# Moving the last attention division into the routing stage, and summing expert outputs in the output tensor

## The chip, the cores and the metric

The kernel runs on one core of one Trainium2 chip. The metric is the device time of one execution in microseconds (us). A core has five engines that run their own instruction streams and meet through semaphores: TensorE (PE; its weight loads are listed as PEld), VectorE (DVE), ScalarE (ACT), GpSimd (POOL) and SyncE (SP). SP issues nearly all transfers here; POOL issues those that add to memory or scatter by index.

## The reference

Two transformer blocks in float32 over T = 4096 rows (2 batches of S = 2048) of D = 256 columns, 16 heads of DK = 16.

```python
x = x + attn1(layernorm(x))              # relative-position attention, 16 heads
# second block, on f = layernorm(x), with its own residual added on top of x:
qkv = layernorm(f)*g1 + b1 @ w_qkv + b_qkv
o   = softmax(q k^T / 4) v               # "plain" attention, 16 heads
f2  = f + o @ w_o + b_o
h   = layernorm(f2)*g2 + b2
top-2 of 8 experts by h @ gate_w + gate_b, softmax over the two
out = x + f2 + sum over the two experts of weight * (relu(h W1 + b1) W2 + b2)
```

## The kernel before

Five stages follow each other, each a block of instruction streams that begins and ends with all engines meeting; behind each block SP clears the block's semaphores, one by one, and the engines meet again.

1. `rel_projection` and `rel_attention`: the first attention.
2. `middle_stage`: output projection of the first attention, residual (written to `acc_rows`, as x), layer norms (`f_rows`), and q, k, v of the second attention.
3. `plain_attention` (from L162): 32 head steps t (2 batches of 16 heads), one after another. PE scores, DVE takes row maxima from PSUM, ACT takes exponentials, PE weighs the values. A head's unnormalised output and, in one extra row, its denominators end in `ob`, which holds four heads (U = 4). Every fourth head the four are divided: SP writes the denominators to DRAM (L290), reads them back spread over 128 partitions (L293), DVE inverts them (L393), SP writes the reciprocals (L295) and reads them back broadcast (L298) into `recb`; then POOL multiplies `ob` by `recb` into `done` (L362) and SP stores `done` into `ot_rows` (L308). Up to the seventh group this happens while the next heads run. The last group (batch 1, heads 12 to 15) is divided after the last head, in the functions `spread_reciprocals`, `invert` and `store_o` called at the stage's end, with the multiplication on DVE (L424).
4. `load_small` (L1545) loads eight small vectors and weights in a block of its own, issued by SP at L1555, and waits for all. Then `route_stage` (L1843): eight groups g of G = 512 rows; groups 0 to 3 are batch 0, groups 4 to 7 batch 1. SP loads `ot` (L1925, a group's columns of `ot_rows`) and `res` (L1926, its rows of `f_rows`) into two buffers each. PE's `project(g)` multiplies by `w_o`, beginning with the bias (L1989, L1994); DVE's `residual(g)` adds `res`, and computes the layer norm's moments; POOL's `add_f2(g)` adds the result onto `acc_rows`; DVE's `normalise(g)` writes the rows into `pay`; PE's `logits(g)` transposes them (L2019) and multiplies by the gate; DVE's `choose`, `weights` and `places` find the two experts and the row's place in the sorted table, with PE's `ranks` in between; POOL's `scatter(g)` writes the rows there. PE's order is: transpose of `b1r`, project(0), then for each g project(g+1), ranks(g-1), logits(g). DVE's order is: constants, then for each g residual(g), choose(g-1), normalise(g), weights(g-1), places(g-1), and at the end a table of expert blocks.
5. `expert_stage` (L2243): 29 blocks of 384 sorted rows. PE is the busy engine; POOL adds each finished block's rows into `acc_rows` by index (L2326), three scatters a block. When the last has landed, SP copies `acc_rows` (its first T rows) into `out` with one transfer (L2314) and waits for it.

`acc_rows` has T + 384 rows; the rows behind T take the sums of padding rows. Waits are written by hand throughout; there is no planner.

Of the kernel before, what the change touches and what calls it, by code (L numbers as in the profile page):

```python
# [9 lines left out]
ALU = mybir.AluOpType  # L10
# [151 lines left out]
def plain_attention(nc, ident, sel, qd, kd, vd, den_d, rec_d, ot_rows):  # L162
# [19 lines left out]
    with ExitStack() as ctx:  # L182
# [21 lines left out]
        den = sb("den", [P, U * S // P])  # L204
        rec = sb("rec", [P, U * S // P])
        recb = sb("recb", [P, U, G])
        ob = sb("ob", [P, U, G])
        done = sb("done", [P, U, G])
# [9 lines left out]
        s_fm, s_nf = sem("s_fm"), sem("s_nf")  # L218
# [44 lines left out]
        def _(sp):  # L263
# [55 lines left out]
            for it in range(HEADS // U):  # L319
                for p in range(U):  # L320
                    t = U * it + p
                    if t + lead < HEADS:
                        load_stacks(t + lead, p + lead)
                    if p == 0:
                        spread_reciprocals(t, it)
                    if t + 1 < HEADS:
                        send_m(t + 1, p + 1)
                    if p == 0:
                        store_o(t, it)
            for k in range(U):  # L330
# [35 lines left out]
        def _(dve):  # L366
# [57 lines left out]
            dve.tensor_tensor(out=done[:, :, :], in0=ob[:, :, :], in1=recb[:, :, :], op=ALU.mult  # L424
                              ).then_inc(s_ml.h, 1)
# [1119 lines left out]
def load_small(nc, name, pairs, adds=()):  # L1545

    with ExitStack() as ctx:
        s_ld, s_add = sems = [ctx.enter_context(nc.semaphore(n)) for n in (name + "_ld", name + "_add")]
        ctx.callback(clear_semaphores, nc, sems)
        blk = ctx.enter_context(nc.Block())  # L1550
        @blk.sync
        def _(sp):
            with nc.allow_non_contiguous_dma(reason="small vectors, once"):
                for dst, src in pairs:
                    sp.dma_start(dst, src).then_inc(s_ld, 16)  # L1555
            sp.wait_ge(s_ld, 16 * len(pairs))

        @blk.vector
        def _(dve):
            if adds:  # L1560
                dve.wait_ge(s_ld, 16 * len(pairs))
                for out, a, b in adds:
                    dve.tensor_tensor(out=out, in0=a, in1=b, op=ALU.add).then_inc(s_add, 1)
                dve.wait_ge(s_add, len(adds))


# [276 lines left out]
def route_stage(nc, A, ot_rows, f_rows, acc, xs, wo, bo, ident, gate, gain, gb, b1_t, onehot, tab):  # L1843
# [8 lines left out]
    with ExitStack() as ctx:  # L1852
# [12 lines left out]
        res, f2 = (sb(n, [P, 2, TPG, D]) for n in ("res", "f2"))  # L1865
        pay = sb("pay", [P, NPAY, TPG, XW])
        ot, hT = sb("ot", [P, 2, CH, G]), sb("hT", [P, 2, CH, G])
# [26 lines left out]
        b1r = sb("b1r", [NE * FC, P])  # L1894
# [17 lines left out]
        s_b, s_bt, s_b1, s_tab, s_ps = (sem(n) for n in ("s_b", "s_bt", "s_b1", "s_tab", "s_ps"))  # L1912
# [6 lines left out]
        def _(sp):  # L1919
            sp.dma_start(b1r[:, :], A["ffn_b1"].rearrange("e (f p) -> (e f) p", p=P)).then_inc(s_b, 16)  # L1920
# [20 lines left out]
        def _(pool):  # L1941
# [23 lines left out]
            for g in range(NG):  # L1965
                if g >= 1:
                    add_f2(g - 1)
                if g >= 2:
                    scatter(g - 2)
# [9 lines left out]
        def _(pe):  # L1979
            def project(g):  # L1980
                q = g % 2
                pe.wait_ge(s_ot[q], 16 * (g // 2 + 1))
# [48 lines left out]
            pe.wait_ge(s_b, 16)  # L2031
# [34 lines left out]
        def _(dve):  # L2066
# [33 lines left out]
            def residual(g):  # L2100
                q = g % 2
                dve.wait_ge(s_ld[q], 16 * (g // 2 + 1))
                if g >= 2:
                    dve.wait_ge(s_ad[q], 16 * (g // 2))
# [124 lines left out]
            for g in range(NG):  # L2229
                residual(g)  # L2230
                if g >= 1:
# [11 lines left out]
def expert_stage(nc, A, xs, acc, out, ident, gain, b1_t, onehot, tab):  # L2243
# [9 lines left out]
    with ExitStack() as ctx:  # L2253
# [33 lines left out]
        s_pick, s_wt, s_yb, s_y, s_out = (sem(n) for n in ("s_pick", "s_wt", "s_yb", "s_y", "s_out"))  # L2287
# [4 lines left out]
        def _(sp):  # L2292
# [21 lines left out]
            sp.dma_start(out, acc[0:T, :]).then_inc(s_out, 16)  # L2314
            sp.wait_ge(s_out, 16)
# [218 lines left out]
def program(nc, A, out):  # L2534
# [10 lines left out]
    acc = dram("acc_rows", (T + BT, D))  # L2545
# [6 lines left out]
    with ExitStack() as top:  # L2552
# [18 lines left out]
        plain_attention(nc, ident, sel, q2, kl2, v_rows, den_d, rec_d, ot_rows)  # L2571


        with ExitStack() as three:
# [4 lines left out]
            with ExitStack() as st:  # L2579
# [4 lines left out]
                load_small(nc, "l3", [(bo[:, :], bcast_rows(A["ffn_b_o"])),  # L2584
                                      (wo[:, :, :], A["ffn_w_o"].rearrange("(c p) n -> p c n", p=P)),
                                      (gate[:, :, :], A["ffn_gate_w"].rearrange("(c p) e -> p c e", p=P)),
                                      (gb[:, :], bcast_rows(A["ffn_gate_b"]))]
                           + [(gain[:, k, c:c + 1], column(A[n], c)) for c in range(CH)
                              for k, n in enumerate(("ffn_ln2_g", "ffn_ln2_b"))])
# [25 lines left out]
```

## Time and profile before

| what | value |
|---|---|
| time, median of 3 runs (range) | 4359.0 us (4358.93 to 4363.57) |
| span of the profiled execution, first to last instruction | 4340.7 us |
| median less span (the profiled execution's own time is not listed apart) | 18.3 us |
| PE busy | 3962.5 us, 91% |
| DVE busy | 3486.0 us, 80% |
| ACT busy | 2981.4 us, 69% |
| POOL busy | 1446.1 us, 33% |
| granted TensorE clock, mean | 0.951 of 2.4 GHz |

The busy shares are means over stages; the page's row of 40 slices shows PE at 9 tenths in most slices and lower in slices 18, 19, 33 and 34 and at the end, where stages change. A time of an engine's row is its start on the span; an instruction's length stands beside it.

### The profile page before, as it was taken

To read this page: it belongs to the slowest core of one execution; us is meant where nothing else is said; L and a number is where in the kernel's file an instruction comes from. 1 tells how busy PE (TensorE), PEld (TensorE's weight loads), DVE (VectorE), ACT (ScalarE), POOL (GpSimd) and SP (SyncE) were. 2 spreads that over 40 slices of the span, in tenths; PEclk is the share of its full clock that TensorE was granted. 3 is DMA by queue.
4 is the path that set the end of the run, shared out by engine and by line. 5 is a ranking of instruction groups with operands and counts; after the bars stand their busy time and mean duration, and the time that the engine had idled before them with its cause. 6 is when DMAs were issued, how large, how long until landed. Compare 5 with 4: busy or idle time off the path is not lost. (4 is left out here: it accounts for less than half of the span.)

```text
span 4340.7 us, 77253 instructions
## 1 busy us (share of the span) xinstructions
PE 3962.5 (91%) x26592; PEld 2108.1 (49%) x26592; DVE 3486.0 (80%) x6304; ACT 2981.4 (69%) x5821; POOL 1446.1 (33%) x1405
## 2 busy tenths in 40 slices
PE   8699999999999999996799999999999996599997
PEld 5355555555455555544433333333333333499997
DVE  6788888888888888835688898888888872477775
ACT  4078888888788878881148888888888883266664
POOL 0356666666666666641100000000000001522232
PEclk9599999999999999998879999999999997699998
DMA  8566666666676667635652323223323303676664
GB/s 312 152 160 171 165 171 165 170 165 170 159 172 165 170 160 172 164 81 188 201 99 31 53 38 47 44 40 46 50 36 48 43 7 89 172 218 172 170 179 110
DMA packets 486195, 556.39 MB, mean 128 GB/s; under 512 B 60260, under 2 KB 426836, under 8 KB 476524
## 3 DMA queue, kind: packets, MB, share of 16 engines
q1 hardware_dynamic: 465980, 526.94, 49.1%
q0 software_dynamic: 19824, 24.52, 3.4%
q8 instruction: 211, 3.46, 0.4%
q14 instruction: 180, 1.47, 0.1%
HBM read 347.67 MB, written 206.76 MB: 128 GB/s over the span
## 5 line engine op out<-in xcount | busy, mean ns | idle before, releaser
L371 DVE TENSOR_REDUCE pa_pm<-pa_psA 128x2 f32<-128x1024 f32 x1024 | 1207.9, 1219 | 134.9 <-PE pa_psA L460 134.8
L1098 ACT ACTIVATE ra_p<-ra_psS 128x512 f32<-128x512 f32 x2048 | 1082.0, 606 | 315.1 <-PE ra_psS L1175 223.8
L434 ACT ACTIVATE pa_p<-pa_psS 128x512 f32<-128x512 f32 x2048 | 1063.5, 604 | 247.4 <-PE pa_psS L486 243.1
L1009 DVE TENSOR_REDUCE ra_pm<-ra_psA 128x1 f32<-128x896 f32 x1024 | 1112.7, 1087 | 147.6 <-PE ra_psA L1133 132.7
L486 PE MATMUL pa_psS<-pa_qs,pa_zs 50*128 50x512 f32 x2048 | 793.2, 464 | 77.6 <-ACT pa_p L434 64.2
L460 PE MATMUL pa_psA<-pa_zs,pa_qs 48*128 48x512 f32 x2048 | 796.7, 472 | 38.0 <-DMA pa_zs<-k_halves 17.8
L1133 PE MATMUL ra_psA<-ra_zs,ra_qs 48*128 48x512 f32 x2048 | 729.9, 450 | 19.1 <-DVE ra_pm L1011 8.4
L1175 PE MATMUL ra_psS<-ra_qs,ra_zs 50*128 50x512 f32 (+3 forms) x2176 | 699.6, 406 | 28.4 <-ACT ra_p L1098 17.9
L486 PEld LDWEIGHTS pa_psS<-pa_qs,pa_zs 50*128 50x128 f32 x2048 | 342.2, 185 | 626.0 <-ACT pa_p L434 607.0
L1206 PE MATMUL ra_psO<-ra_p,ra_vs 128*32 128x512 f32 (+3 forms) x6400 | 551.0, 449 | 0.0
L1175 PEld LDWEIGHTS ra_psS<-ra_qs,ra_zs 50*128 50x128 f32 x2176 | 350.4, 186 | 409.0 <-ACT ra_p L1098 318.4
L497 PE MATMUL pa_psO<-pa_p,pa_vs 128*32 128x512 f32 x4096 | 547.2, 606 | 0.0
L460 PEld LDWEIGHTS pa_psA<-pa_zs,pa_qs 48*128 48x128 f32 x2048 | 346.6, 189 | 207.4 <-DVE pa_pm L371 160.0
L1133 PEld LDWEIGHTS ra_psA<-ra_zs,ra_qs 48*128 48x128 f32 x2048 | 321.8, 191 | 133.0 <-DVE ra_pm L1011 70.3
L344 POOL COPY pa_vs<-pa_vall 128x256 f32<-128x256 f32 x32 | 12.7, 399 | 1055.4 <-PE pa_psO L497 1024.6
L949 POOL TENSOR_TENSOR ra_blk<-ra_blk 128x508 f32<-128x508 f32 x128 | 162.8, 1272 | 413.2 <-DMA ra_blk<-window_rows 392.1
L2355 PE MATMUL mo_psH<-mo_hp,mo_w_parts 128*128 128x384 f32 x1392 | 284.0, 340 | 5.9 <-DVE mo_w_parts L2441 5.9
L2369 PE MATMUL mo_psY<-mo_w_parts,mo_hid_parts 128*128 128x256 f32 x2088 | 283.6, 281 | 0.4 <-DVE mo_hid_parts L2511 0.4
L2326 POOL DMA_INDIRECT acc_rows<-mo_y,mo_ids x87 | 154.5, 1775 | 386.5 <-DVE mo_y L2496 368.8
L2369 PEld LDWEIGHTS mo_psY<-mo_w_parts,mo_hid_parts 128*128 128x128 f32 x2088 | 271.9, 189 | 4.8 <-DVE mo_hid_parts L2511 1.0
L1206 PEld LDWEIGHTS ra_psO<-ra_p,ra_vs 128*32 128x32 f32 x6400 | 192.9, 109 | 121.1 <-ACT ra_p L1098 64.0
L1104 ACT ACTIVATE ra_sw<-ra_sw,ra_nm 128x256 f32<-128x256 f32 x512 | 243.8, 530 | 0.0
(247 smaller groups left out, 4947.2 us busy)
## 6 DMA issues: line engine op xcount, KB each, us to landing
relative_rows<-ra_rst SPq DMA_DIRECT2D x128, 512.0 KB, 3.9
ra_blk<-window_rows SPq DMA_DIRECT2D x128, 512.0 KB
mo_w_raw<-ffn_W SPq DMA_DIRECT2D x58, 1024.0 KB, 5.4
ra_zs<-k_halves SPq DMA_DIRECT2D x192, 248.0 KB, 7.1
ra_dl<-relative_rows SPq DMA_DIRECT2D x128, 256.0 KB, 4.7
window_rows<-ra_pc SPq DMA_DIRECT2D x128, 256.0 KB
pa_qs<-q_halves SPq DMA_DIRECT2D x192, 128.0 KB, 6.2
pa_zs<-k_halves SPq DMA_DIRECT2D x192, 128.0 KB, 6.8
```

What stands on the lines that cost most here:

```text
L371: dve.reduce_max(pm[:, par, 2 * a:2 * a + 2], psA[w][:, :, :], AX.X).then_inc(s_am.h, 1)
L434: act.activation(pr[:, i % NPR, :], psS[:, slot(i), :], ACT.Exp).then_inc(s_ex.h, 1)
L460: last = pe.matmul(psA[w][:, half, :], qs[0:PR, k % U, i * P:(i + 1) * P], zs[0:PR, k % U, e * G:(e + 1) * G], start=True, stop=True)
L486: pe.matmul(psS[:, slot(i), :], zs[at:at + PR + NP2, p % U, z * P:(z + 1) * P], qs[at:at + PR + NP2, p % U, c * G:(c + 1) * G], start=True ...
L497: last = pe.matmul(psO[32 * m:32 * m + 32, :], vs[:, p % 2, 4 * (k % 4) + m, :], pr[:, (4 * k + m) % NPR, :], start=k % 4 == 0, stop=k % 4 ...
L1009: dve.reduce_max(pm[:, q, i, 2 * left:2 * left + 1], psA[w][:, lo:lo + 2 * G - P], AX.X).then_inc(s_far.h, 1)
L1098: act.activation(dst, psS[:, slot(i), :], ACT.Exp if kind == "E" else ACT.Copy).then_inc(s_cp.h, 1)
L1133: last = pe.matmul(psA[w][:, half * G:(half + 1) * G], qs[0:PR, q, i * P:(i + 1) * P], zs[0:PR, q, at:at + G], start=True, stop=True)
L1175: last = pe.matmul(dst[:, lo:hi], zs[at:at + PR + NP2, q, z * P:(z + 1) * P], qs[at:at + PR + NP2, q, c * G + lo:c * G + hi], start=True, ...
L1206: last = pe.matmul(psO[32 * m:32 * m + 32, lo:hi], v[:, z, :], pr[:, (4 * k + m) % NPR, lo:hi], start=n == 0, stop=n == 3, tile_position=( ...
L2355: last = pe.matmul(psH[:, u % 3, 0:BT], w1[:, q, x, c, f * P:(f + 1) * P], hp[:, q, z, c, :], start=c == 0 and m == 0, stop=c == CH - 1 an ...
L2369: last = pe.matmul(psY[:, j, 0:D], hid[:, x, u % NHID, j * P:(j + 1) * P], w2[:, q, z, f, :], start=f == 0 and m == 0, stop=f == FC - 1 an ...
```

## The change

The denominators, `ob`, `recb` and `done` become buffers that live through stages 3 and 4 (`last`). `plain_attention` ends when DVE has copied the last head into `ob`; the last division runs in `route_stage`: SP's denominator write, read, reciprocal write and broadcast read come first in SP's stream, DVE's reciprocal stands behind residual(0), POOL's multiplication behind add_f2(0), and SP's four stores of `done` stand ahead of the loads of group 3. Groups 0 to 3 need none of that result; SP waits for the stores before it loads group 4. `load_small` is gone: its loads and `b1r` are issued in `plain_attention` behind the sends of heads 1 to 3 (`ahead`), and the loads of routing's groups 0 and 1 behind those of heads 29 and 30. `acc_rows` is gone too: its place is taken by the output tensor, now T + 384 rows, of which the host returns the first T; the last copy L2314 goes. Core of the diff:

```diff
 plain_attention, SP:
+                    if t in ahead:
+                        if t >= HEADS - U:
+                            s_ob.wait(sp, 64 * (1 + NH // U))
+                        for dst, src in ahead[t]:
+                            sp.dma_start(dst, src).then_inc(s_ahead.h, 16)
+            s_ahead.wait(sp, 16 * sum(len(pairs) for pairs in ahead.values()))
...
-            spread_reciprocals(HEADS, HEADS // U)
-            store_o(HEADS, HEADS // U)
-            s_ob.wait(sp, 64 * (HEADS // U + 1))
+            s_ob.wait(sp, 64 * (HEADS // U))
 plain_attention, DVE, behind the last keep_head:
-            invert(HEADS // U)
-            s_rr.wait(dve, 64 * (HEADS // U + 1))
-            s_ob.wait(dve, 64 * (HEADS // U))
-            dve.tensor_tensor(out=done, in0=ob, in1=recb, op=ALU.mult).then_inc(s_ml.h, 1)
+            s_nf.wait(dve, HEADS + 1)
 route_stage, SP:
-            sp.dma_start(b1r[:, :], A["ffn_b1"]...).then_inc(s_b, 16)
-            for g in range(NG):
+            sp.dma_start(den_d.rearrange("u (c q) -> c u q", c=4), ob[DK:P:32, :, :]).then_inc(s_dw, 16)
+            sp.wait_ge(s_dw, 16)
+            sp.dma_start(den4[:, :], den_d...).then_inc(s_dr, 16)
+            sp.wait_ge(s_rec, 1)
+            sp.dma_start(rec_d..., rec4[:, :]).then_inc(s_rw, 16)
+            sp.wait_ge(s_rw, 16)
+            for c in range(4):
+                sp.dma_start(recb[32 * c:32 * c + DK, :, :], ...rec_d...).then_inc(s_rr, 16)
+            for g in range(2, NG):
                 q = g % 2
-                if g >= 2:
-                    sp.wait_ge(s_yo, 2 * (g - 1))
+                if g == 3:
+                    sp.wait_ge(s_ml, 1)
+                    for c in range(4):
+                        sp.dma_start(ot_rows[...], done[32 * c:32 * c + DK, :, :]).then_inc(s_ob, 16)
+                sp.wait_ge(s_yo, 2 * (g - 1))
+                if g == NG // 2:
+                    sp.wait_ge(s_ob, 64)
                 sp.dma_start(ot[:, q, :, :], ov[g]).then_inc(s_ot[q], 16)
                 sp.dma_start(res[:, q, :, :], rv[g]).then_inc(s_ld[q], 16)
-                if g == 1:
+                if g == 3:
                     (the two writes of padding rows)
 route_stage, POOL, behind add_f2(0):
+                if g == 1:
+                    pool.wait_ge(s_rr, 64)
+                    pool.tensor_tensor(out=done, in0=ob, in1=recb, op=ALU.mult).then_inc(s_ml, 1)
 route_stage, DVE, behind residual(0):
+                if g == 0:
+                    dve.wait_ge(s_dr, 16)
+                    dve.reciprocal(rec4[:, :], den4[:, :]).then_inc(s_rec, 1)
 expert_stage, SP:
-            sp.dma_start(out, acc[0:T, :]).then_inc(s_out, 16)
-            sp.wait_ge(s_out, 16)
 program:
-        plain_attention(...)
-                load_small(nc, "l3", [...])
+                ahead = {1: small[0:3], 2: small[3:6], 3: small[6:9]}
+                ahead.update({HEADS - 3 + g: [(ot2[:, g, :, :], ov[g]), (res2[:, g, :, :], rv[g])] for g in range(2)})
+                plain_attention(..., last, ahead)
 kernel:
-    out = nc.dram_tensor("out", (T, D), ...)
+    out = nc.dram_tensor("out", (T + BT, D), ...)
-    return r.results[0]["out"].reshape(NB, S, D)
+    return r.results[0]["out"][0:T].reshape(NB, S, D)
```

PE's and DVE's waits for groups 0 and 1 and for `b1r` go as well, since the stage before ends only when those loads have landed.

## Rows read from the trace of the kernel before

**Rows 1.** The page's first line.

```profile
span 4340.7 us, 77253 instructions
```

**Rows 2.** Timeline at attention's end: start us, length us, engine, line, operation, count.

```profile
3617.81 0.69 DVE L389 COPY pa_ob<-pa_psA 128x512 f32<-128x512 f32 x1 [32.79 <-PE pa_psA L473]
...
3624.04 0.55 DVE L393 RECIPROCAL pa_rec<-pa_den 128x64 f32<-128x64 f32 x1 [5.54 <-DMA pa_den<-denominators]
...
3626.10 1.73 SPq L298 DMA_DIRECT2D pa_recb<-reciprocals  x4
3632.61 2.29 DVE L424 TENSOR_TENSOR pa_done<-pa_ob,pa_recb 128x2048 f32<-128x2048 f32 x1 [8.02 <-DMA pa_recb<-reciprocals]
3634.93 2.69 SPq L308 DMA_DIRECT2D ot_rows<-pa_done  x4
3643.14 0.36 SPq L1555 DMA_DIRECT2D bo<-ffn_b_o  x1
```

**Rows 3.** Waits of SP's queue, 3610 to 3800 us: total us, times, longest us.

```profile
SPq L182 <- DMA ot_rows<-pa_done: 3.1, 1, 3.1
```

**Rows 4.** Timeline at routing's beginning.

```profile
3649.48 0.57 SPq L1920 DMA_DIRECT2D ro_b1r<-ffn_b  x1
...
3649.95 0.42 DVE L2080 TENSOR_TENSOR ro_boh<-bo,ro_boh 128x256 fp32r<-128x256 f32 x1
...
3650.10 0.58 SPq L1925 DMA_DIRECT2D ro_ot<-ot_rows  x1
...
3654.66 1.22 PE L1989 MATMUL ro_psY<-ro_boh,ro_share 128*128 128x512 f32 x2 [2.28 <-DMA ro_ot<-ot_rows]
```

**Rows 5.** Stretches: busy us of PE, PEld, DVE, ACT, POOL; granted clock; DMA share; GB/s.

```profile
3621.00:3622.00 1.00, 0.00 (x0) 0.00 (x0) 0.00 (x0) 0.00 (x0) 0.00 (x0) 0.50 0.05 16
3658.00:3659.00 1.00, 1.00 (x6) 0.88 (x5) 0.13 (x1) 0.00 (x0) 0.00 (x0) 0.97 1.08 386
```

**Rows 6.** Waits of SP's queue during heads 0 to 3, 2260 to 2420 us.

```profile
SPq L275 <- PE pa_psO L497: 33.0, 4, 9.1
```

**Rows 7.** The same stretches' view for the last two heads.

```profile
3520.00:3618.00 98.00, 89.04 (x518) 29.70 (x510) 38.24 (x39) 77.61 (x150) 0.40 (x1) 1.00 0.01 1
```

**Rows 8.** Timeline of routing's groups 0 and 1, on DVE and PE.

```profile
3663.84 0.17 DVE L2120 TENSOR_SCALAR ro_ve<-ro_moments 128x4 f32<-128x4 f32 x1
...
3671.43 1.20 PE L1989 MATMUL ro_psY<-ro_boh,ro_share 128*128 128x512 f32 x2
...
3672.93 0.17 DVE L2146 TENSOR_TENSOR ro_dif<-ro_top 128x4 f32<-128x4 f32 x1
...
3673.78 1.38 DVE L2130 TENSOR_SCALAR ro_pay<-ro_f,ro_mean,ro_rs 128x256 f32<-128x256 f32 x4
...
3678.71 1.07 PE L2019 MATMUL ro_psT<-ident,ro_pay 128*128 128x128 f32 x8
...
3683.36 1.20 PE L1989 MATMUL ro_psY<-ro_boh,ro_share 128*128 128x512 f32 x2
```

**Rows 9.** The division's products, by tile: ns min/median/max, first and last start.

```profile
L362 POOL TENSOR_TENSOR pa_done<-pa_ob,pa_recb x8: 4560/4572/4582, 2254.3 to 3474.6; 128x2048 f32<-128x2048 f32 x8
```

**Rows 10.** Line L98 alone (DVE, both inputs in SBUF), and the timeline around one.

```profile
L98 DVE TENSOR_TENSOR mid_moments<-mid_stats x48: 149/158/2316, 1993.1 to 2125.4; 128x4 f32<-128x4 f32 x48
...
2061.47 2.35 POOL L1678 TENSOR_TENSOR mid_rb<-mid_res,mid_bo 128x1024 f32<-128x1024 f32 x1 [16.38 <-DMA mid_res<-attn_x]
2061.60 2.39 DVE L98 TENSOR_TENSOR mid_moments<-mid_stats 128x4 f32<-128x4 f32 x3
```

**Rows 11.** Timeline at the kernel's end, and that line's time to landing.

```profile
4323.49 0.62 SPq L2314 DMA_DIRECT2D out<-acc_rows  x1
...
DMA to landing us min/median/max: 14.9/14.9/14.9
```

**Rows 12.** One expert block's first scatter, and the landing times of L2326.

```profile
4126.02 1.91 POOL L2326 DMA_INDIRECT acc_rows<-mo_y,mo_ids  x1 [11.53 <-DVE mo_y L2496]
...
DMA to landing us min/median/max: 3.7/4.7/5.9
```

More of the change, by code:

```diff
@@ L159, in body_turns, with plain_attention @@
     return out
-def plain_attention(nc, ident, sel, qd, kd, vd, den_d, rec_d, ot_rows):
+def plain_attention(nc, ident, sel, qd, kd, vd, den_d, rec_d, ot_rows, last, ahead):
     body = body_turns()
@@ L203, in plain_attention @@
         mrow = sb("mrow", [NT, NP2, P], F32R)
[L204 to L208, printed above, removed]
+        ob, den, rec, recb, done = last
         psA = [ps(f"psA{n}", [P, 2, G]) for n in range(2)]
@@ L1543, in _ @@
                         transposed(g + 1)
[L1545 to L1564, printed above, removed]
 def middle_stage(nc, A, ident, ot_rows, x1_rows, f_rows, q2, kl2, v_rows):
@@ L1840, with route_stage @@
 PARTS = ((0, 0), (0, 1), (1, 0))
-def route_stage(nc, A, ot_rows, f_rows, acc, xs, wo, bo, ident, gate, gain, gb, b1_t, onehot, tab):
+def route_stage(nc, ot_rows, f_rows, acc, xs, wo, bo, ident, gate, gain, gb, b1r, ot, res, last, den_d, rec_d, b1_t, onehot,
+                tab):
     TT = T // P
@@ L1863, in sem @@
             return sems[-1]
-        res, f2 = (sb(n, [P, 2, TPG, D]) for n in ("res", "f2"))
+        f2 = sb("f2", [P, 2, TPG, D])
+        ob, den4, rec4, recb, done = last
         pay = sb("pay", [P, NPAY, TPG, XW])
-        ot, hT = sb("ot", [P, 2, CH, G]), sb("hT", [P, 2, CH, G])
+        hT = sb("hT", [P, 2, CH, G])
         stats = sb("stats", [P, 2, TPG, 6])
@@ L1967, in _ @@
                     add_f2(g - 1)
+                if g == 1:
+                    pool.wait_ge(s_rr, 64)
+                    pool.tensor_tensor(out=done[:, :, :], in0=ob[:, :, :], in1=recb[:, :, :], op=ALU.mult
+                                       ).then_inc(s_ml, 1)
                 if g >= 2:
@@ L2240, in _, with expert_stage @@
             table()
-def expert_stage(nc, A, xs, acc, out, ident, gain, b1_t, onehot, tab):
+def expert_stage(nc, A, xs, acc, ident, gain, b1_t, onehot, tab):
     NU = NBLK * FC
@@ L2531, in _, with program @@
             finish(NBLK - 1)
-def program(nc, A, out):
+def program(nc, A, acc):
     def dram(name, shape, dt=F32):
@@ L2583, in program @@
                 gb = sb(st, "gate_bias", [P, NE])
[L2584 to L2589, printed above, removed]
@@ L2590, in program @@
-                route_stage(nc, A, ot_rows, f_rows, acc, xs, wo, bo, ident, gate, gain, gb, b1_t, onehot, tab)
-            expert_stage(nc, A, xs, acc, out, ident, gain, b1_t, onehot, tab)
+                b1r = sb(st, "b1_rows", [NE * FC, P])
+                ot2, res2 = sb(st, "ot2", [P, 2, CH, G]), sb(st, "res2", [P, 2, TPG, D])
+                last = [sb(st, n, shape) for n, shape in (
+                    ("ob4", [P, U, G]), ("den4", [P, U * S // P]), ("rec4", [P, U * S // P]), ("recb4", [P, U, G]),
+                    ("done4", [P, U, G]))]
@@ new lines, in program @@
+                small = [(bo[:, :], bcast_rows(A["ffn_b_o"])),
+                         (wo[:, :, :], A["ffn_w_o"].rearrange("(c p) n -> p c n", p=P)),
+                         (gate[:, :, :], A["ffn_gate_w"].rearrange("(c p) e -> p c e", p=P)),
+                         (gb[:, :], bcast_rows(A["ffn_gate_b"])),
+                         (b1r[:, :], A["ffn_b1"].rearrange("e (f p) -> (e f) p", p=P))]
+                small += [(gain[:, k, c:c + 1], column(A[n], c)) for c in range(CH)
+                          for k, n in enumerate(("ffn_ln2_g", "ffn_ln2_b"))]
@@ new lines, in program @@
+                ov = ot_rows.rearrange("(c p) (g t) -> g p c t", p=P, t=G)
+                rv = f_rows.rearrange("(g j p) c -> g p j c", p=P, j=TPG)
+                ahead = {1: small[0:3], 2: small[3:6], 3: small[6:9]}
+                ahead.update({HEADS - 3 + g: [(ot2[:, g, :, :], ov[g]), (res2[:, g, :, :], rv[g])] for g in range(2)})
+                plain_attention(nc, ident, sel, q2, kl2, v_rows, den_d, rec_d, ot_rows, last, ahead)
+                route_stage(nc, ot_rows, f_rows, acc, xs, wo, bo, ident, gate, gain, gb, b1r, ot2, res2, last, den_d,
+                            rec_d, b1_t, onehot, tab)
@@ L2594 @@
+            expert_stage(nc, A, xs, acc, ident, gain, b1_t, onehot, tab)
 def kernel(**inputs):
```

30 lines of the change are left out of this document (17 added, 13 removed).

## The prediction

> **What bounds the kernel now.** I read the page first: PE is busy in most of the span [rows 1], so a change that touches only stage borders can save only time in which PE has nothing to do. The timeline at attention's end shows such a time. DVE copies the last head at 3617.81 for 0.69, so at 3618.50 the attention itself is done; then come the reciprocal, the broadcast read, a multiplication of 2.29 and four stores, one waiting for the other, and the next block's first instruction stands at 3643.14 [rows 2]. The timeline at routing's beginning goes on: first instruction at 3649.48, first projection on PE at 3654.66, which waited for its load `ot` [rows 4]. So 36.2 us pass between the last head and the first projection. The second such time is the end: SP issues the copy into `out` at 4323.49 and it lands 14.9 us later [rows 11]. Both lie wholly on the path: nothing else runs beside them.
>
> **The change part by part.**
>
> *The border of the two stages.* Before, SP's stores take 2.69 from 3634.93 [rows 2] and their landing is waited for another 3.1 [rows 3], so the block's work ends at 3640.72. From there to 3643.14 are 2.42 us: engines meet, 32 semaphores are cleared, engines meet again. After the change this border starts when DVE's copy is seen. The reader can take 0.03 us for that, as between the multiplication's end (3634.90) and the first store (3634.93) [rows 2]. There is one semaphore more, at most 2.42/32 = 0.08 us. Routing begins at 3618.50 + 0.03 + 2.42 + 0.08 = 3621.03, where it began at 3649.48: 28.45 us earlier, the division's chain and the small loads' block both gone from here.
>
> *The first projection.* It waited for `ot`, 5.18 us behind routing's start. Now `ot`, `res`, `b1r` and the weights have landed before; what is left is DVE's preparation of the bias, which ends at 3649.95 + 0.42 = 3650.37, 0.89 behind the start [rows 4]. With 0.05 for the hand-over PE starts at 3621.97 instead of 3654.66: **32.7 us earlier**, the four loads of groups 0 and 1 included. At that time the granted clock is already down at its 1.2 GHz level (0.50 at 3621 to 3622, after PE's last work at attention's end), as it was before; under work it was back near 2.4 GHz at 3658 to 3659 [rows 5]. I leave the first projection's length as it was.
>
> *The loads moved into the heads.* Nine small loads stand behind the sends of heads 1 to 3, three at each, at under half a microsecond of SP's time apiece (0.36 for the first [rows 2]). SP then waits for heads anyway: 33.0 us in four waits, the longest 9.1 [rows 6]; against 1.5 us that costs nothing, and without the cover it would delay a head's loads by those 1.5 us three times, 4.5 us at most. The four loads of 512 KB behind heads 29 and 30 meet a transfer queue at 0.01 of its share over the last two heads [rows 7], and no head is left to load. Nothing is waited for at the end, since even the second pair goes out before head 31 begins.
>
> *The division's new place.* I follow it from routing's start. Its denominators are written and read back while DVE works on group 0. The reciprocal stands behind residual(0), whose last instruction ended at 3664.01 [rows 8]; 32.7 earlier is 3631.3. It takes 0.55 and delays normalise(0) behind it on DVE by about that. From its end to the broadcast reads 1.51 passed, the four issues took 1.73, and the product could start 6.51 behind the first of them [rows 2]: reads issued at 3633.4 to 3635.1, product ready to start at 3639.9.
>
> *SP behind these waits.* The loads of group 2, which before went out as soon as a buffer was free, now stand behind the broadcast reads: at 3635.1. They take between 4.56 (group 0's, from issue to use [rows 4]) and 6.51 (the broadcast reads themselves, which run just ahead of them on the same queue), so `ot` lands at 3639.7 to 3641.6. PE wants it for project(2), at 3671.43 before [rows 8], now 3638.7, with the reciprocal's delay 3639.2. It is late by 0.5 to 2.4; I take 1.5, near the middle, because the reads ahead are small but unfinished. PE is filled with project, ranks and logits one behind the other here, so the loss stays.
>
> *POOL.* The product takes 4.57 there [rows 9] where DVE took 2.29: 3639.9 to 3644.5. Behind it on POOL stand add_f2(1), which nobody waits for until group 3's residual, and scatter(0). That needs the ranks which PE finishes just before the transposes of group 1, at 3678.71 before [rows 8], 3647.5 now (with the 1.5). Three microseconds of room: hidden.
>
> *DVE beside POOL's product.* Two rows disagree. The product itself ran eight times beside DVE's maxima from PSUM within 4560 to 4582 ns [rows 9], as if neither saw the other. But line L98, additions of 4 elements with both inputs in SBUF, has a median of 158 ns and a longest of 2316, and that one began beside an addition on POOL of 2.35 and ended when it did [rows 10]. The first such DVE instruction in the product's time is L2146, 3672.93 before, 3640.7 now; it then waits for 3644.5, 3.8 us. The Trainium skill (SBUF — State Buffer, "Who interferes with whom") says that a DVE instruction with two SBUF inputs and a GpSimd instruction that reads SBUF exclude each other for the whole instruction. By that rule the stall is there; by the maxima's row alone it is not, and the two sums lie at most 0.7 us apart. I take the stall, as in rows 10. What is late next: normalise(1), which ended at 3673.78 + 1.38 = 3675.16 before, 2.23 behind L2146's start, now at 3646.7; PE's transposes behind it are due at those 3647.5 [rows 8]. Hidden by 0.8 if `ot` is 1.5 late; if `ot` is in time the stall costs 0.7 in its place. With nothing beside it, it would cost its 3.8.
>
> *SP once more.* Group 3's loads stand behind the product and the stores: 3644.5 + 2.7 = 3647.2, landing at 3651.8 to 3653.7. project(3) was at 3683.36 [rows 8], now due at 3652.2: late by 0 to 1.5, I take 0.3. Group 4 waits for the stores to land, 3.1 behind their last issue, and is wanted two groups later: nothing. The two padding writes move from group 1 to group 3 and are needed at routing's end.
>
> *Clearing.* Routing clears 43 semaphores instead of 37: 0 to 6 x 0.08 = 0.45, I take 0.4.
>
> *The end.* Without the copy SP goes on at 4323.49 to what followed its landing: **14.9 us less** [rows 11]. The sums themselves go to another tensor by the same instructions.
>
> *Sum:* 32.7 - 1.5 - 0.3 - 0.4 + 14.9 = **45.4 us**. The span falls from 4340.7 [rows 1] to 4295.3. The profiled execution's own time is not shown; the median 4359.0 lies 18.3 above the span, and I keep that: **4313.6 us**, a gain of 1.04%. About 0.2%, 8.7 us, can be told from no change.
>
> **The rivals.**
>
> *Routing gives back more.* SP's stream is now a chain of five waits ahead of the groups' loads. Against a large loss: only groups 2 and 3 are near. At the upper bounds `ot(2)` costs 2.4, `ot(3)` 1.5, the stall 3.8 if it finds no cover, clearing 0.45; and PE's shorter or longer rests move the clock's falls within routing, which I bound by one more projection at 1.2 GHz, half of the 5.9 us that project(0) took before. Together 11 us lost instead of 2.2: 4322. Chance 0.18.
>
> *More is won.* The clock had fallen less than 1.5 us before the new first projection. If it is still up, the 3.3 us of PE work up to 3658 halve, and loads at their lower bound give 1.3 back: 4311 or a little less, 4308 with a better phase later. Chance 0.08.
>
> *The border stays hidden or the copy's time returns.* If the last scatters' landing or something else outside the span grows with the output (9% more rows), or if the border holds waits that I don't see, half the sum is lost: 4336. Rows 2 and 11 speak against it, since PE rests and the transfers are the only work. Chance 0.02.
>
> *Slower.* The sums go to the tensor that is the kernel's output. If adding there lands later than in `acc_rows`, each of 29 blocks can wait: a block's first scatter waits for the landing of the block before. Now POOL rests 11.53 per block for DVE, while a landing ends 4.7 from its issue, 2.8 behind the instruction's 1.91 [rows 12], so 8.7 are spare; to undo 45 us, 28 blocks must lose 1.6 each: a landing of 4.7 + 8.7 + 1.6 = 15.0 us decides, and 16.0 would give 4359.0 + 28 = 4387. Against it: the copy wrote the same tensor in 14.9 for all 4 MB [rows 11]. Chance 0.03.
>
> **How the numbers follow.** Forecast 0.68, more won 0.08, more given back 0.18, half 0.02, slower 0.03; the last 0.01 lies in between, as no change. The forecast's own range is 4309 to 4318. The range for 8 in 10 reaches into both neighbours, 4305 to 4326. Faster by over 0.2% are the first three and the half: 0.96; same 0.01; slower 0.03.
>
> **What would show it.** In the changed kernel's profile: the last copy into `ob` and the first projection some 4.2 us apart at the median clock of 0.5; project(2) ended by a wait for `ot`, 0.5 to 2.4 us; L2146 some 4 us long or late beside POOL's product; group 2's loads issued some 14 us behind routing's start; no copy behind the last scatter. I am wrong if attention's heads grow, if routing from its first projection to its end grows by more than 5 us, or if POOL's rest ahead of a block's first scatter leaves its 11.5 us.

## The result, and the profile after

The changed kernel took 4328.9 us (median of 4 runs, 4313.75 to 4336.2) beside 4360.9 us for the kernel before (4 runs, 4358.9 to 4363.6): ratio 0.9923, 95% interval 0.9904 to 0.9942. It is faster, as forecast, by 32.0 us instead of 45.4, and lies 2.9 us above the range's end of 4326. The profiled run took 4336.2 us on a span of 4334.5, so 1.7 us lie around a span, not the 18.3 that the prediction kept.

First the border of attention and routing in the profile after, in the timeline (start us, length us, engine, line, operation; in brackets the idle time ahead and what ended it).

```profile
3647.96 0.69 DVE L390 COPY ob<-pa_psA 128x512 f32<-128x512 f32 x1 [32.80 <-PE pa_psA L470]
...
3651.27 0.59 SPq L1898 DMA_DIRECT2D denominators<-ob  x1
3651.31 0.34 PE L2029 MATMUL ro_psL<-ident,b_rows 64*128 64x64 f32 x1 [3.41 <-PEq L68]
...
3651.72 0.42 DVE L2077 TENSOR_TENSOR ro_boh<-bo,ro_boh 128x256 fp32r<-128x256 f32 x1
3652.20 1.22 PE L1987 MATMUL ro_psY<-ro_boh,ro_share 128*128 128x512 f32 x2 [0.56 <-DVE ro_boh L2077]
```

The copy ends at 3648.65 and the first projection starts at 3652.20: 3.55 us, where it was 36.16 [rows 2, 4]; 3.47 was forecast. But the whole stretch stands 30 us later on the span than in the profile of before, so something ahead of it grew by that much, in code that the change doesn't touch.

Then routing. The timeline of SP, POOL, DVE and PE around the two projections that came late:

```profile
3660.58 1.50 POOL L1938 DMA_DIRECT2D out<-ro_f  x1 [7.74 <-DVE ro_f L2104]
...
3662.49 0.55 DVE L2230 RECIPROCAL rec<-den 128x64 f32<-128x64 f32 x1
...
3663.07 0.33 SPq L1902 DMA_DIRECT2D reciprocals<-rec  x1
...
3667.17 1.73 SPq L1905 DMA_DIRECT2D recb<-reciprocals  x4
3668.95 0.43 SPq L1918 DMA_DIRECT2D ot<-ot_rows  x1
...
3673.63 0.19 DVE L2165 TENSOR_TENSOR ro_pay<-ro_whot 128x32 f32<-128x32 f32 x1
3673.82 4.51 POOL L1963 TENSOR_TENSOR done<-ob,recb 128x2048 f32<-128x2048 f32 x1 [11.74 <-DMA recb<-reciprocals]
...
3675.11 1.22 PE L1987 MATMUL ro_psY<-ro_boh,ro_share 128*128 128x512 f32 x2 [5.91 <-DMA ot<-ot_rows]
...
3681.25 3.16 SPq L1918 DMA_DIRECT2D ot<-ot_rows  x1
...
3682.32 0.19 DVE L2172 TENSOR_TENSOR ro_rk<-ro_psR,ro_base 128x32 f32<-128x32 f32 x1 [8.49 <-PE ro_psR L2005]
...
3690.08 1.22 PE L1987 MATMUL ro_psY<-ro_boh,ro_share 128*128 128x512 f32 x2 [2.88 <-DMA ot<-ot_rows]
```

project(2) waited 5.91 us for its `ot` and project(3) 2.88; before, neither waited [rows 8]. SP issued group 2's load at 3668.95, behind the broadcast reads, and these only when the reciprocals' write had landed, 3.77 us after its issue had ended. POOL's product began at 3673.82, when DVE had just finished `weights` and had nothing to do until 3682.32.

Last the end: the last scatter in the timeline; then what SP's queue waited for from 4316 us on (total us, times, longest us); then the drain, the instruction with which POOL's part of the block ends (length in ns three times, then its start), first in the changed kernel and then in the kernel before.

```profile
4325.01 1.56 POOL L2324 DMA_INDIRECT out<-mo_y,mo_ids  x1 [0.30 <-issue]
```

```profile
SPq L2253 <- DMA out<-mo_y,mo_ids: 14.6, 1, 14.6
SPq L2253 <- PEq L2253: 3.6, 1, 3.6
```

```profile
L2253 POOLq DRAIN  x1: 10362/10362/10362, 4322.0 to 4322.0; - x1
```

```profile
L2253 POOLq DRAIN  x1: 10377/10377/10377, 4316.7 to 4316.7; - x1
```

There is no copy any more. SP sees the scatters landed at 4328.8, and then waits 3.6 us more for the other engines: POOL's drain runs from 4322.0 to 4332.4. Before, the drain had the same length (4316.7 to 4327.1) and was over while the copy [rows 11] ran.

**Stages.** So that the untouched parts can be set apart, this table cuts each profile at the same instructions: the first projection of the middle stage, the first score matmul of plain attention, the end of the last copy into `ob`, the first matmul with `w_o` in routing (1.0 us behind the projection's start), and the starts of the first and the last expert matmul into `mo_psH`. Times in us; "cut" kernels leave out the first attention (below).

| kernel | before the middle stage | middle | plain attention | border | routing | experts | tail |
|---|---|---|---|---|---|---|---|
| before, 4 profiles | 1985.6, 1995.7, 1999.9, 1992.2 | 173.5 to 175.7 | 1456.8 to 1466.4 | 36.7 to 37.2 | 148.5 to 149.4 | 505.9 to 506.9 | 29.4 |
| changed, 4 profiles | 2015.2, 1999.0, 2006.0, 1996.9 | 176.4 to 177.7 | 1456.5 to 1456.9 | 4.6 | 156.3 to 157.5 | 506.2 to 506.7 | 17.9 to 18.1 |
| before_cut | 137.5 | 173.6 | 1456.8 | 37.1 | 147.1 | 515.0 | 29.6 |
| copy_only_cut | 136.9 | 177.0 | 1456.7 | 36.7 | 148.0 | 515.7 | 18.4 |
| division_only_cut | 137.3 | 177.6 | 1456.8 | 4.5 | 155.4 | 513.5 | 29.8 |
| after_cut | 136.9 | 178.2 | 1456.9 | 4.6 | 154.7 | 512.2 | 18.5 |
| loads_first | 1997.5 | 176.3 | 1458.0 | 4.6 | 152.3 | 506.3 | 18.2 |
| loads_first_cut | 137.1 | 174.5 | 1464.6 | 4.6 | 152.0 | 515.4 | 18.7 |
| reciprocal_first_cut | 135.6 | 174.4 | 1457.2 | 4.6 | 148.5 | 516.1 | 18.6 |
| early_cut | 137.6 | 175.0 | 1464.2 | 4.6 | 148.2 | 512.3 | 18.8 |
| early | 2005.4 | 176.1 | 1457.1 | 4.6 | 148.6 | 507.2 | 18.1 |
| wait_landing_cut | 136.1 | 172.9 | 1456.8 | 4.6 | 158.3 | 514.0 | 20.0 |

By the means of four profiles, what the change touches moves by -32.3 us at the border, +7.8 in routing and -11.4 in the tail, together -35.9 us; the ranges of the four are at most 1.2 us wide. The stretch before the middle stage, which the change doesn't touch, differs by up to 18 us between profiles of one and the same kernel, and plain attention by up to 10.

### The profile page after: what moved, and what is told of

It reads as the page before. It is cut to its first block and busy times, and to the rows that moved or that the text cites. A ratio compares the mean times of both kernels' runs of the same rounds, so it can differ in the third digit from the quotient of the medians.

```text
span 4334.5 us, 77229 instructions
## 1 busy us (share of the span) xinstructions
PE 3979.1 (92%) x26592; PEld 2115.1 (49%) x26592; DVE 3485.6 (80%) x6303; ACT 2983.3 (69%) x5821; POOL 1450.1 (33%) x1406
## 5 line engine op out<-in xcount | busy, mean ns | idle before, releaser
L457 PE MATMUL pa_psA<-pa_zs,pa_qs 48*128 48x512 f32 x2048 | 796.0, 472 | 38.4 <-DMA pa_zs<-k_halves 18.2
L2324 POOL DMA_INDIRECT out<-mo_y,mo_ids x87 | 154.8, 1779 | 386.1 <-DVE mo_y L2494 368.4
```

What stands on the lines that cost most here:

```text
L457: last = pe.matmul(psA[w][:, half, :], qs[0:PR, k % U, i * P:(i + 1) * P], zs[0:PR, k % U, e * G:(e + 1) * G], start=True, stop=True)
```

## The experiments

Theory A: the change is worth those 35.9 us, and what is left is the spread of untouched stages, the first attention above all. Theory B: the change slows the first attention itself. The smaller questions: why routing grew, and why the end gave 11.4 instead of 14.9.

**The change taken apart, without the first attention.** The cut kernels write zeros in place of its result:

```diff
-            rel_attention(nc, ident, sel, masks, q2, k_sides, v_rows, e_stack, evc, ev_side, dr_r, dr_p,
-                          den_d[0:UN, :], rec_d[0:UN, :], ot_rows)
+            no_first_attention(nc, ot_rows)   # four transfers of zeros into ot_rows
```

copy_only_cut adds to that, in the kernel before, the output tensor as `acc` and the loss of the copy; division_only_cut is the changed kernel with `acc_rows` and the copy put back.

before_cut: 

> The kernel before, with the first attention left out: zeros are written in place of its result, so the output is not the reference's. The first attention takes about 1725 us and its heads differ from run to run in the profiles (54.2 us, some 57 to 65). Theory A (the first attention's heads are what spreads): about 2630 us, and the five times lie within 3 us. Theory B (the spread comes from the rest or from around the program): the five times spread by 5 us or more.

after_cut: 

> The changed kernel, with the first attention left out in the same way. Theory A (the change is worth what the two profiles show behind the first attention: 32.6 at the border, less 5.5 for two later loads in routing, 11.4 at the end): 38 to 40 us under before_cut. Theory B (the changed kernel itself is slowed in what it did not touch): under 34. The sum of the prediction: 45.

copy_only_cut: 

> before_cut with one part of the change: the sums are kept in the output tensor and the last copy is gone; the division stays at attention's end. Theory A (GpSimd's last drain, hidden behind the copy before, stands open by 3.5 us): 11.4 us under before_cut. The prediction's term: 14.9. Rival (adding into the output tensor lands later): 0 to 5, or slower.

division_only_cut: 

> after_cut with the sums in a tensor of their own and the last copy back: only the division and the loads are moved. Theory A: 27 us under before_cut (32.6 at the border less 5.5 in routing). The prediction's terms: 30.5 (32.7 less 1.5, 0.3, 0.4). Its rival that routing gives back more: 22 to 27.

Medians of 5 runs: 2499.8 (2498.4 to 2505.3), 2469.1 (2463.6 to 2470.0), 2490.5 (2486.4 to 2491.1) and 2476.1 us (2474.1 to 2477.4). The 2630 us expected of before_cut were 130 too many: the stretch before the middle stage falls by 1848 us in the table, not by 1725. The runs of one kernel still spread by 3 to 7 us, and before_cut's 6.9 is what its theory B expected; but the standard deviations are 1.4 to 3.2 us, beside 7.9 for the whole kernel (below). So most of the spread is the first attention's, not all.

By the means (2501.0, 2467.1, 2489.6, 2475.8) the copy is worth 11.4 +- 1.5, the division 25.2 +- 1.4 and both 33.9 +- 1.9 (one standard error). The copy's share is theory A's figure and not the forecast 14.9; the division's is 1.8 under A's 27, inside the 22 to 27 of the prediction's rival that routing gives back more, and not 30.5. The whole misses what A expected (38 to 40) and lies at theory B's bound by the means, and under it by the medians (30.7). That is no support for a slower first attention, which isn't in these kernels: in the two profiles the touched stages alone give 36.1 us, and the untouched middle and expert stages differ by +4.6 and -2.8.

**Both kernels again.**

after_again: 

> The changed kernel once more, unchanged. Theory A (the first attention's heads spread by chance in both kernels): the stretch up to the middle stage's first projection, 1985.6 in the first profile of before and 2015.2 in the first of the changed kernel, comes out somewhere from 1975 to 2020; the medians stay some 30 to 38 us apart, with a spread of 10 us or more in each. Theory B (the changed kernel slows the first attention): again near 2015, and the changed kernel's profiles all lie above those of before. Border 4.5, routing 155 to 158 and the tail 18 in both theories.

before_again: 

> The kernel before once more, unchanged, for one profile. Theory A (the first attention's heads spread by chance in both kernels): its length up to the middle stage's first projection, 1985.6 in the first profile, comes out elsewhere between 1985 and 2015. Theory B (only the changed kernel's first attention is slowed): within 3 us of 1985.6 again. Border 37.2, routing 147 to 150 and the tail 29.5 in both.

before_look3: 

> The kernel before, unchanged, a third profile. So far its first attention ended at 1985.6 and 1995.7, the changed kernel's (code untouched there) at 2015.2, 1999.0, 1997.5 and 2005.4. Theory A (one spread for both kernels): 1980 to 2015, and before and changed overlap once there are four of before. Theory B (the changed kernel, whose tensors lie elsewhere in memory, is slowed there by 10 us or more): 1985 to 1996.

changed_look3: 

> The changed kernel, unchanged, a third profile. Theory A: its first attention ends anywhere from 1980 to 2015, below 1996 as likely as not. Theory B: above 1997 again.

before_look4: 

> A fourth profile of the kernel before. Theory A: 1980 to 2015. Theory B: 1985 to 1996.

changed_look4: 

> A fourth profile of the changed kernel. Theory A: 1980 to 2015. Theory B: above 1997 again.

after_again had a median of 4319.8 us (6 runs, 4309.9 to 4326.1) beside 4353.8 of before on the same chip: ratio 0.9910, interval 0.9889 to 0.9931. The single runs took 4355.4, 4354.2 and 4356.6 us (before), 4326.3 and 4318.4 us (changed). Over all 37 runs the kernel before has a mean of 4356.5 us with a standard deviation of 7.9 (4342.5 to 4376.4); the changed kernel over 12 runs 4322.4 and 7.4. The difference is 34.1 +- 2.5 us, beside 35.9 by the stages.

The stretch before the middle stage ended at 1985.6 to 1999.9 in before and, with the two further kernels whose code is the same up to there, at 1996.9 to 2015.2 in six of changed. They overlap now: before_look3 (1999.9) and changed_look4 (1996.9) came out against theory B, changed_look3 (2006.0) as B has it. But the means lie 10 apart, with a standard error of 4. The timed runs leave only 35.9 - 34.1 = 1.8 +- 2.5 us for all untouched stages together. So a slowdown of a few us there is not excluded and stays open. One of 10 us or more would fit the times only if the other untouched stages won some 8 us; in the profiles they win about 2 (middle stage +2.4, plain attention -4.3, experts +0.2), so theory B in that form is unlikely, not refuted. The middle stage is 2 us longer in all four profiles of changed than in those of before, while the cut kernels with the same tensors lie on both sides (172.9 to 178.2); its cause stays open too.

One head shows what a slow one looks like. Head 11 took 55 us in the first profile of before and 64 to 65 in the first of changed. First changed, then before: SP's issues there.

```profile
796.09 3.21 SPq L775 DMA_DIRECT2D ra_blk<-window_rows  x1
799.35 1.86 SPq L760 DMA_DIRECT2D relative_rows<-ra_rst  x1
```

```profile
789.05 0.45 SPq L778 DMA_DIRECT2D ra_blk<-window_rows  x1
790.06 0.37 SPq L763 DMA_DIRECT2D relative_rows<-ra_rst  x1
```

The same transfers took 3.21 and 1.86 us to issue instead of 0.45 and 0.37, and POOL waited up to 19.0 us in that head for `window_rows` instead of 14.3. From one head's transpose of its row maxima to the next's, the median is 54.3 to 54.7 us in every profile of the two kernels; leaving out the first head, 3 to 15 of 30 take more than 54.6, up to 64.3, heads 11, 18 and 25 in each of the eight profiles. What makes an issue slow, and whether slow issues make the other slow heads, is not shown.

**Routing: the order of SP's queue.**

```diff
 route_stage, SP: loads_first
             sp.dma_start(den4[:, :], ...).then_inc(s_dr, 16)
+            load(2)                              # ot and res of group 2
             sp.wait_ge(s_rec, 1)
...
+            load(3)
             sp.wait_ge(s_ml, 1)
...
```

Behind the four stores and their landing follow load(4), load(5), the two padding writes, load(6) and load(7).

loads_first: 

> The changed kernel with SP's queue in another order in routing: group 2's loads ahead of the write of the reciprocals and the broadcast reads, group 3's ahead of the four stores, the two padding writes behind group 5's loads. Theory A (routing's loss is group 2's and group 3's projections waiting for loads behind the division): routing falls from 157 to 150 to 152, PE's two waits for ot (5.9 and 2.9) go, and the median falls by 5 to 6 us, less than the spread. Theory B (routing is longer since its first groups start at the lower clock, or since DVE or POOL are held up by the product): routing stays at 155 or more.

loads_first_cut: 

> The same order of SP's queue without the first attention, so the output is not the reference's. Theory A: 5 to 6 us under after_cut's 2469.1, so 2463 to 2464, with routing at 148 to 150 instead of 154.7. Theory B: within 1.5 us of after_cut, routing at 154 or more.

Both waits for `ot` are gone, yet routing fell only to 152.3 and 152.0, 3 us short of before. loads_first took 4314.4 us (6 runs, 4305.0 to 4327.1), loads_first_cut 2464.5 (4.6 under after_cut by the median, 3.1 +- 2.0 by the mean). Timeline of loads_first:

```profile
3658.59 4.51 POOL L1965 TENSOR_TENSOR done<-ob,recb 128x2048 f32<-128x2048 f32 x1 [14.32 <-DMA recb<-reciprocals]
...
3659.93 3.33 DVE L2181 TENSOR_TENSOR ro_prod<-ro_hot,ro_rk 128x32 f32<-128x32 f32 x2
3663.05 1.32 POOL L1940 DMA_DIRECT2D out<-ro_f  x1
...
3663.29 0.22 DVE L2183 TENSOR_REDUCE ro_posf<-ro_prod 128x8 f32<-128x64 f32 x1
...
3664.49 1.19 PE L1989 MATMUL ro_psY<-ro_boh,ro_share 128*128 128x512 f32 x2 [0.25 <-DVE ro_f L2106]
...
3664.78 1.08 POOL L1948 DMA_INDIRECT sorted_rows<-ro_pay,ro_pos  x1 [0.40 <-issue]
```

Here is the stall that the prediction took from [rows 10]: two multiplications with both inputs in SBUF, 0.29 us in the changed kernel, took 3.33 and ended 0.16 us after POOL's product did (3663.10). It agrees with the Trainium skill (SBUF — State Buffer, "Who interferes with whom"), by which such a DVE instruction and a GpSimd instruction that reads SBUF exclude each other.

But it isn't shown that the stall costs the 3 us. POOL's first scatter came 29.5 us behind the projection's start, instead of 26.1 before (32.0 in the changed kernel), and POOL itself was the last that it waited for: product, then an addition, until 3664.37, while the positions from DVE were ready at 3663.87 in spite of the stall. In the kernel before the same scatter waited for DVE:

```profile
3680.80 1.08 POOL L1953 DMA_INDIRECT sorted_rows<-ro_pay,ro_pos  x1 [12.03 <-DVE ro_pos L2188]
```

That scatter matters, since from it on POOL's 64 scatters and the additions between them follow each other to the end with no rest over 2.2 us (before, 26.1 to 125.7 us behind the first projection; PE's last projection starts at 82.9). In all eighteen profiles the first expert matmul comes 121.7 to 127.1 us behind the first scatter's start, which itself lies between 25.7 and 32.2 us behind the first projection. So the late product, through POOL, accounts for the 3 us as far as the trace shows it.

**Routing: the division's start.** One line moved in DVE's stream, with SP's order left as the change has it:

```diff
 route_stage, DVE: reciprocal_first_cut
-                residual(g)
                 if g == 0:
                     dve.wait_ge(s_dr, 16)
                     dve.reciprocal(rec4[:, :], den4[:, :]).then_inc(s_rec, 1)
+                residual(g)
```

reciprocal_first_cut: 

> after_cut with one thing moved: DVE's reciprocal stands ahead of group 0's residual instead of behind it, SP's order as in the changed kernel; the first attention is left out, so the output is not the reference's. The reciprocals are then ready some 9 us earlier, and SP is through the division's reads when group 2's loads are due. Theory A (the two late loads are all of routing's loss): PE's waits for ot go and routing falls from 154.7 to 148 to 150. Theory B (GpSimd's product, now beside DVE's work of group 1, makes a DVE instruction with two SBUF inputs wait for its 4.5 us, as 3.33 instead of 0.29 in the profile of loads_first): routing 151 to 154.

Routing fell to 148.5 us, where before_cut has 147.1, and the time to 2456.8 (2455.6 to 2463.9), 8.8 +- 2.1 under after_cut by the means (on another chip, where the kernel before had a median of 4355.6 us, beside 4351.1 on after_cut's). SP, POOL and DVE in its timeline:

```profile
1774.47 0.34 SPq L1922 DMA_DIRECT2D reciprocals<-rec  x1
1775.94 1.73 SPq L1925 DMA_DIRECT2D recb<-reciprocals  x4
1778.66 0.38 SPq L1938 DMA_DIRECT2D ot<-ot_rows  x1
...
1783.34 4.52 POOL L1983 TENSOR_TENSOR done<-ob,recb 128x2048 f32<-128x2048 f32 x1 [2.87 <-DMA recb<-reciprocals]
...
1785.44 2.59 DVE L2131 TENSOR_TENSOR ro_moments<-ro_stats 128x4 f32<-128x4 f32 x3
```

The broadcast reads go out 5.1 us behind the first projection's start (1770.80), 15.0 in the changed kernel, and group 2's load 7.9 instead of 16.75. The stall is there again (2.59 us; 0.32 for the same three additions in the changed kernel's group 1), but in a place where it delays little: project(2) starts 16.8 us behind the first projection, as before, and the first scatter 26.9. Theory A's figure came out although B's stall did occur.

**Both, and the product on DVE.**

```diff
 early = reciprocal first; SP: load(2), load(3) behind the broadcast reads, then stores, load(4), load(5), paddings; and
 route_stage, POOL
-                if g == 1:
-                    pool.wait_ge(s_rr, 64)
-                    pool.tensor_tensor(out=done, in0=ob, in1=recb, op=ALU.mult).then_inc(s_ml, 1)
 route_stage, DVE, behind residual(1)
+                if g == 1:
+                    dve.wait_ge(s_rr, 64)
+                    dve.tensor_tensor(out=done, in0=ob, in1=recb, op=ALU.mult).then_inc(s_ml, 1)
```

early_cut: 

> The reciprocal ahead of group 0's residual, the product on DVE between group 1's residual and group 0's choice (2.3 us there instead of 4.5 on GpSimd), group 2's and 3's loads ahead of the stores, the padding writes behind group 5's loads; first attention left out. Theory A and B both: no wait for ot, no stalled DVE instruction, routing 148 to 151. A rival (DVE itself is what sets routing's pace, so that its 2.3 us come back whole): 151 to 153.

early: 

> early_cut with the whole computation. Routing at 150 to 152 instead of 157, and 5 to 7 us under the changed kernel: about 4313 to 4316 where the changed kernel had 4320 to 4329, less than the spread of one run; the first attention between 1980 and 2020.

Timeline of early: SP's chain, and the product on DVE.

```profile
3645.71 0.33 SPq L1908 DMA_DIRECT2D reciprocals<-rec  x1
3647.18 1.73 SPq L1911 DMA_DIRECT2D recb<-reciprocals  x4
3650.04 0.39 SPq L1901 DMA_DIRECT2D ot<-ot_rows  x1
...
3657.71 2.28 DVE L2231 TENSOR_TENSOR done<-ob,recb 128x2048 f32<-128x2048 f32 x1
```

Routing is 148.2 and 148.6 us: what the kernel before had, with the division inside, and less than the 150 to 152 expected of early. DVE's 2.28 us do not come back. early_cut took 2460.4 (2452.4 to 2464.8), no better than the one moved line. early took 4314.3 us (4 runs, 4310.0 to 4318.8; ratio to before 0.9899, interval 0.9870 to 0.9927), 8.1 +- 3.1 under the changed kernel's mean: the fastest version of the study by its stages.

**The end.**

```diff
 expert_stage, POOL, behind the last block: wait_landing_cut
+            for q in range(2):
+                pool.wait_ge(s_sc[q], 16 * BJ * ((NBLK + 1 - q) // 2))
```

wait_landing_cut: 

> after_cut in which GpSimd waits at the end of the expert stage for the last scatters' landing before its block ends, so the output is not the reference's. In the changed kernel's profile GpSimd's drain runs 10.4 us from the last scatter's issue and ends 3.6 us behind the landing. Theory A (the drain has a length of its own): it starts some 6.8 us later and still takes 10.4, and the tail behind the last expert matmul grows from 18.4 to about 25. Theory B (the drain lasts as long as the transfers are under way): it shrinks to a few us and the tail is 15 to 18.

It took 2464.4 us (2462.2 to 2468.8), by the means 2.0 +- 1.8 under after_cut although its tail is longer, 20.0 beside 18.5. Stages that it doesn't touch differ by more between the two profiles (middle 5.2 shorter, routing 3.6 longer), so the tail alone is read here. First the drain in after_cut, then in this kernel, with SP's wait for the other engines:

```profile
L2273 POOLq DRAIN  x1: 10309/10309/10309, 2449.0 to 2449.0; - x1
```

```profile
L2273 POOLq DRAIN  x1: 4829/4829/4829, 2455.2 to 2455.2; - x1
...
SPq L2273 <- PEq L2273: 5.0, 1, 5.0
```

Neither theory holds as put. Started behind the landing the drain takes 4.8 us instead of 10.3, so part of it is time in which the scatters are under way (in the changed kernel it starts 0.7 us behind the first of the last three, not at the last one's issue, and ends 5.8 behind the end of the last one's instruction); but these 4.8 us stay, and the tail grows by 1.5 instead of shrinking or growing by 6.8. What the 4.8 us consist of is not shown.

## Why the prediction went wrong where it did

The prediction named a sign against itself that came true: routing, from its first projection to its end, grew by 7.8 us, more than the 5 allowed. The step that failed is the division's chain in routing, in the two terms "SP behind these waits" and "Group 3's loads"; the end was mis-sized besides.

**The border (32.7): right.** Measured 32.3 over four profiles each, 32.6 in the first pair. The clock stood at its lower level at the first projection (0.50 at 3651 to 3652), as taken.

**The small loads and the four ahead (nothing): right.** Plain attention took 1456.5 to 1456.9 us with them, 1456.8 to 1466.4 without; the longer ones are spread, since loads_first_cut and early_cut reach 1464.6 and 1464.2 with the loads.

**"SP behind these waits" (1.5, at most 2.4): wrong, and the first failed step.** project(2) was due when forecast (17.0 us behind the first projection, 17.2 forecast), and the load took 6.2 us, within the bounds given. Its issue was 3.65 us late: 16.75 behind the projection's start instead of 13.1. 1.0 us of that is project(0), which ran longer at the lower clock than in the first profile of before (its first eight matmuls with `w_o` 3.62 instead of 3.07; granted clock 0.50 from 3652.2 to 3656, where before it was back at 0.97 from 3658, 3.3 us behind the start), so that the reciprocal ended 10.85 us behind the projection's start and not 9.9; about half of it is chance, since project(0) ends 6.3 to 7.5 us behind its start in the four profiles of before and 7.2 to 7.5 in those of changed. The other 2.6 are the reciprocals' landing: the step took the 1.51 us from the reciprocal to the broadcast reads from [rows 2], where nothing else is on the queues, and here they are 4.13. The write follows POOL's addition of 512 KB (3660.58) and lands 3.77 us behind its issue's end (3.4 to 3.9 in all seven profiles with this order); 1.1 in reciprocal_first_cut and early, where it goes out ahead of that addition; 5.8 and 6.3 in loads_first and loads_first_cut, behind three such transfers. This fits a write that is held up by the large transfers ahead of it; no run changes that alone.

**Group 3's loads (0.3, at most 1.5): mis-sized by 2.6.** They stand in the step "SP once more". The product started late for the same reason, and behind the four stores one load took 3.16 us to issue instead of some 0.4 (3.17 in reciprocal_first_cut; 0.36 in early, where it stands ahead of the stores).

Together routing grew by 7.8 us instead of 2.2. That the division's late start is the cause is shown: with the reciprocal moved, and nothing else, routing is back within 1.4 us of before_cut. How much of that is the earlier start and how much the shorter landing is not separated. The clearing (0.4) can't be told from nothing: from the last scatter's end to the first expert matmul there are 24.0 to 24.7 us before and 23.9 to 25.4 after.

**DVE's stall (taken, hidden): the mechanism was right, not the place.** In the changed kernel there was none, since POOL's product came so late that DVE was resting; in loads_first and reciprocal_first_cut it was there, with 3.33 and 2.59 us. Whether it would cost something if the loads came in time (0.7 in the forecast) is not shown: in loads_first POOL was busy longer than DVE was held up. There the room that the step "POOL" gives the product was gone; in the changed kernel it was there, since the first scatter waited 4.6 us for DVE's positions.

**The end (14.9): mis-sized, 11.4.** The step let SP go on at once "to what followed its landing" and didn't ask which engine would be last then; that nothing else runs beside the copy, as the prediction has it, was wrong. POOL's drain was in the trace of before as well, 10.4 us long (4316.7 to 4327.1), and nothing but the copy covered it.

**The rival on the output tensor: refuted.** The landings of the scatters stayed at 4.7 us in the median, POOL's rest ahead of a block at 11.5, and the expert stage within 1 us.

**The time around the span (18.3): wrong, but it stands on both sides and cancels in the gain.** It is 1.7 us. The profile of before was quicker than any timed run (4340.7 + 1.7 = 4342.4, where 37 runs lie from 4342.5 to 4376.4), and the three runs shown happened to lie within 5 us, so that the range held nothing for a standard deviation of 8 us.

In sum: of the 15.3 us between 4313.6 and 4328.9, 9.5 are terms of the sum (5.6 routing, 3.5 the end, 0.4 the border). The other 5.8 follow from the spread: the median of four was 6.5 above the mean of twelve, 4359.0 is 2.5 above the mean of 37 and pulls the other way, and 1.8 is the open difference between 35.9 and 34.1. The mean of twelve, 4322.4, would have lain inside the range, so that the median fell outside is in part chance; the 9.5 us are not. The rival "routing gives back more" was nearest; its 11 us lost instead of 2.2 are close to the 7.8 + 3.5, but by luck, since the end was not in its reckoning.

## What to carry to other kernels

When a chain of small dependent transfers is moved into a busy stage, price every landing by what will stand ahead of it on the queues, and start the chain ahead of the first large transfer: one moved instruction gave back here most of what two late loads had cost (6.2 of 7.6 us in the cut kernels). When a last transfer is removed, look in the trace for what ended behind its cover. Compare stages cut at the same instructions, and take a profile's own time as span plus what a timed and profiled run shows, before a median of few runs is used as the base.

## What the runs showed of the hardware that was not expected

POOL's drain at the end of the expert block, begun while the last scatters are issued, takes 10.3 to 10.5 us, and 4.8 when it begins after they have landed. The write of the reciprocals landed 1.1, 3.8 or 5.8 us after its issue had ended, with none, one and three transfers of 512 KB issued shortly ahead of it. An SP issue of one 512 KB load took 0.4 us, and 2.9 to 3.2 right behind four stores of 128 KB. The same program on the same data varied by 34 us in 37 runs, most of it in the first attention, where the issue of one and the same transfer took 0.45 or 3.21 us.
